# Attention scores by 64-row matmuls, with the first pass's causal mask added on TensorE

### Which function is being tuned?

```python
def mha(x, mask, Wi, bi, Wo, bo):
    qkv = x @ Wi.T + bi
    q, k, v = jnp.split(qkv, 3, axis=-1)          # each to (B, H, T, 8)
    scores = jnp.einsum('bhqd,bhkd->bhqk', q, k) / math.sqrt(HD)
    scores = scores + mask[None]                   # causal: -inf above the diagonal; plus ALiBi
    attn = jax.nn.softmax(scores, axis=-1)
    out = jnp.einsum('bhqk,bhkd->bhqd', attn, v)
    return out.transpose(0, 2, 1, 3).reshape(B, T, D) @ Wo.T + bo
```

### What was edited?

Every score matmul contracts over the 64 rows of its head, in both passes. Before, it contracted over all 128 partitions, with a query tile that holds zeros in the other head's half; those zero halves, their memset and one of three loads go. In the first pass the causal mask was added by VectorE in the same instruction as the maximum; now TensorE adds it, by two 64-row matmuls of 64 columns each on the diagonal block, and the maximum is a plain `tensor_reduce`. Chunks of at most 256 keys of two heads share a bank and a reduction, so a unit has 40 steps where it had 48 chunks; they keep the 48 half slots, every sixth of which stays empty. In the second pass the mask of a diagonal block is four matmuls of 64 columns in place of two of 128.

```diff
-P1_CHUNKS = [(i, h, c, 512 * c, min(512, P * (i + 1) - 512 * c))
-             for i in range(TB) for h in range(G) for c in range(1 + i // 4)]
+def first_pass():
+    steps = []
+    for i in range(TB):
+        for c in range(1 + i // 4):
+            n = min(512, P * (i + 1) - 512 * c)
+            pairs = ((0, 1),) if n <= 256 else ((0,), (1,))
+            steps += [(i, j, c, n, heads) for heads in pairs for j in range(2)]
+    return steps
...
+HALVES = 48
+STEP_AT = [k - k // 6 if k % 6 < 5 else None for k in range(HALVES)]
...
-        Qop = sb("Qop", [P, 2, 2, 2, T], BF16)
+        Qop = sb("Qop", [P, 2, 2, T], BF16)
...
-                for j in range(2):
-                    r = slice(ROWS * j, ROWS * j + ROWS)
-                    sp.dma_start(Qop[r, par, j, :, cols], qun[u, r, :, cols]).then_inc(c, 16)
+                sp.dma_start(Qop[:, par, :, cols], qun[u, :, :, cols]).then_inc(c, 16)
...
-            def p1_chunk(U, par, kb, nth, k, first=False):
+            def p1_step(U, par, kb, nth, k, first=False):
...
-                pe.matmul(PS[:, 5 + k % 2, 0:n], Qop[:, par, h % 2, h // 2, P * i:P * i + P],
-                          Kop[:, kb, h // 2, k0:k0 + n], start=True, stop=True).then_inc(S["s_p1"], 1)
+                r = slice(ROWS * j, ROWS * j + ROWS)
+                diagonal = 512 * c + n == P * (i + 1)
+                for e, a in enumerate(heads):
+                    last = pe.matmul(PS[:, 5 + k % 2, n * e:n * e + n], Qop[r, par, a, P * i:P * i + P],
+                                     Kop[r, kb, a, 512 * c:512 * c + n], start=True, stop=not diagonal)
+                    if diagonal:
+                        for side in range(2):
+                            at = n * e + n - P + ROWS * side
+                            last = pe.matmul(PS[:, 5 + k % 2, at:at + ROWS], mk1[r, side, :], idb[r, r],
+                                             start=False, stop=side == 1)
+                last.then_inc(S["s_p1"], 1)
...
                 for j in range(2):
-                    bank = PS[:, 2 * (c % 2) + j, :]
-                    last = pe.matmul(bank[:, 0:n], Kop[:, kb, a, P * kt:P * kt + P], Qop[:, par, j, a, q0:q0 + n],
-                                     start=True, stop=not DIAG[t])
-                    if DIAG[t]:
-                        last = pe.matmul(bank[:, 0:P], mk2[:, :], idb[:, :], start=False, stop=True)
+                    r = slice(ROWS * j, ROWS * j + ROWS)
+                    last = pe.matmul(PS[:, 2 * (c % 2) + j, 0:n], Kop[r, kb, a, P * kt:P * kt + P],
+                                     Qop[r, par, a, q0:q0 + n], start=True, stop=not DIAG[t])
+                if DIAG[t]:
+                    for side in range(2):
+                        for j in range(2):
+                            r = slice(ROWS * j, ROWS * j + ROWS)
+                            last = pe.matmul(PS[:, 2 * (c % 2) + j, ROWS * side:ROWS * side + ROWS], mk2[r, side, :],
+                                             idb[r, r], start=False, stop=side == 1)
...
             def maximum(U, par, k):
-                i, h, c, k0, n = P1_CHUNKS[k]
-                chunk = PS[:, 5 + k % 2, 0:n]
-                if k0 + n == P * (i + 1):
-                    wait_apart(dve, S["s_p1"], P1N * U + k + 1)
-                    dve.tensor_tensor_reduce(chunk, chunk, mkw[:, 512 - n:512], 1.0, -3.0e38, ALU.add, ALU.max,
-                                             mx[:, par, i, h, c:c + 1]).then_inc(S["s_p1m"], 1)
-                else:
-                    dve.wait_ge(S["s_p1"], P1N * U + k + 1)
-                    dve.tensor_reduce(mx[:, par, i, h, c:c + 1], chunk, AXX, ALU.max).then_inc(S["s_p1m"], 1)
+                i, j, c, n, heads = P1_STEPS[k]
+                dve.wait_ge(S["s_p1"], P1N * U + k + 1)
+                dve.tensor_reduce(mx[:, par, i, 2 * heads[0] + j:2 * heads[-1] + j + 1:2, c],
+                                  PS[:, 5 + k % 2, 0:n * len(heads)].rearrange("p (h n) -> p h n", n=n), AXX, ALU.max)\
+                    .then_inc(S["s_p1m"], 1)
```

More of the change, by code:

```diff
@@ L52 @@
 K_PARTS = ((slice(0, 1), slice(4, 6)), (slice(1, 4, 2),), (slice(2, 3),))
-P1_CHUNKS = [(i, h, c, 512 * c, min(512, P * (i + 1) - 512 * c))
-             for i in range(TB) for h in range(G) for c in range(1 + i // 4)]
-P1N = len(P1_CHUNKS)
-P1L = G * TB // 2
+def first_pass():
[6 more added lines that the diff above has]
+    return steps
+P1_STEPS = first_pass()
+P1N = len(P1_STEPS)
+P1L = sum(i < TB // 2 for i, *_ in P1_STEPS)
+HALVES = 48
+STEP_AT = [k - k // 6 if k % 6 < 5 else None for k in range(HALVES)]
 P2_JOBS = [(qh, kt, max(512 * qh, P * kt), 512 * (qh + 1) - max(512 * qh, P * kt))
@@ L129, in gelus_before, with build @@
     return UN // B - len(CHUNKS) + len(CHUNKS) * p
-def build(nc, x, cA, rA, cB, moe, router_w, rb_b2, fin, ident, identb, iota, mask, m2, kcon, qcon, out):
+def build(nc, x, cA, rA, cB, moe, router_w, rb_b2, fin, ident, identb, iota, m1, m2, kcon, qcon, out):
     with ExitStack() as ctx:
@@ L155, in build @@
         io8 = sb("io8", [P, E])
-        mkw = sb("mkw", [P, 512])
-        mk2 = sb("mk2", [P, P], BF16)
+        mk1 = sb("mk1", [P, 2, P], BF16)
+        mk2 = sb("mk2", [P, 2, P], BF16)
         mhalf = sb("mhalf", [P, 4])
@@ L275, in _ @@
                 sp.dma_start(xin[:, TB * h:TB * h + TB, :], xv[:, TB * h:TB * h + TB, :]).then_inc(S["c_x"], 16)
-            for dst, src in ((idf[:, :], ident), (idb[:, :], identb.bitcast(BF16)), (io8[:, :], iota), (mkw[:, :], mask),
-                             (mk2[:, :], m2.bitcast(BF16)),
+            for dst, src in ((idf[:, :], ident), (idb[:, :], identb.bitcast(BF16)), (io8[:, :], iota), (mk1[:, :, :], m1.bitcast(BF16)),
+                             (mk2[:, :, :], m2.bitcast(BF16)),
                              (rw[:, :], router_w),
@@ L302, in _ @@
             sp.wait_ge(S["c_con"], 64)
-            sp.wait_ge(S["s_ms"], 4)
             def load(u, par, kb, half):
@@ L329, in minus_max @@
                     r = ROWS * (h % 2) + 8 * 3 + 7
-                    sp.dma_start(Qop[r:r + 17:8, par, h % 2, h // 2, cols], mrow[3 * h:3 * h + 3, par, cols])\
+                    sp.dma_start(Qop[r:r + 17:8, par, h // 2, cols], mrow[3 * h:3 * h + 3, par, cols])\
                         .then_inc(c_m[par][half], 16)
@@ L425, in _ @@
             pool.memset(mx[:, :, :, :, :], -3.0e38).then_inc(S["s_ms"], 1)
-            pool.memset(Qop[:, :, :, :, :], 0.0).then_inc(S["s_ms"], 1)
-            pool.wait_ge(S["s_ms"], 4)
+            pool.wait_ge(S["s_ms"], 3)
             def rstd_of(idx, c):
@@ L719, in project @@
                 last.then_inc(S["s_full"], 1)
-            def p1_chunk(U, par, kb, nth, k, first=False):
-                i, h, c, k0, n = P1_CHUNKS[k]
+            def p1_step(U, par, kb, nth, k, first=False):
+                i, j, c, n, heads = P1_STEPS[k]
                 if k == 0:
-                    pe.wait_ge(c_ldl[par], 48 * (nth + 1))
+                    pe.wait_ge(c_ldl[par], 32 * (nth + 1))
                 if k == P1L:
-                    pe.wait_ge(c_ldr[par], 48 * (nth + 1))
+                    pe.wait_ge(c_ldr[par], 32 * (nth + 1))
                 if k >= 2 or not first:
                     pe.wait_ge(S["s_p1m"], P1N * U + k - 1)
-                pe.matmul(PS[:, 5 + k % 2, 0:n], Qop[:, par, h % 2, h // 2, P * i:P * i + P],
-                          Kop[:, kb, h // 2, k0:k0 + n], start=True, stop=True).then_inc(S["s_p1"], 1)
+                r = slice(ROWS * j, ROWS * j + ROWS)
[9 more added lines that the diff above has]
+                last.then_inc(S["s_p1"], 1)
             def p2_pair(U, par, kb, nth, c):
@@ L769, in phase @@
                     for s in range(SLOTS):
-                        if more:
-                            p1_chunk(U + 1, 1 - par, (j + 1) % 4, nth + par, 2 * s)
+                        if more and STEP_AT[2 * s] is not None:
+                            p1_step(U + 1, 1 - par, (j + 1) % 4, nth + par, STEP_AT[2 * s])
                         p2_pair(U, par, j, nth, s)
@@ L793, in phase @@
                                             y_piece(base + n, which, g0 + done.index(which), b, t)
-                        if more:
-                            p1_chunk(U + 1, 1 - par, (j + 1) % 4, nth + par, 2 * s + 1)
+                        if more and STEP_AT[2 * s + 1] is not None:
+                            p1_step(U + 1, 1 - par, (j + 1) % 4, nth + par, STEP_AT[2 * s + 1])
                         if s == 0 and not (f is None and j == 0):
@@ L820, in _ @@
             for k in range(P1N):
-                p1_chunk(0, 0, 0, 0, k, first=True)
+                p1_step(0, 0, 0, 0, k, first=True)
                 if k == 8:
@@ L830, in _ @@
                     pe.wait_ge(S["s_gT"], 1)
-                if k >= 24 and k % 6 == 0:
-                    j = (k - 24) // 6
+                if k >= 24 and k % 4 == 0:
+                    j = (k - 24) // 4
                     for t in range(4 * j, 4 * j + 4):
```

(19 more changed lines are left out.)

### Where does the old version spend its time?

One profiled execution on the slowest core, in us unless ns is written; L12 is line 12 of the kernel. 1 busy time (PEld: TensorE's weight loads), 2 busy tenths in 40 slices (PEclk: granted clock), 3 DMA queues, 4 the chain that ended last, 5 costly groups with the idle time before them and its releaser, 6 DMA issues.

```text
span 1676.2 us, 33128 instructions
## 1 busy us (share of the span) xinstructions
PE 1460.0 (87%) x9729; PEld 717.1 (43%) x9888; DVE 1131.6 (68%) x3539; ACT 1004.2 (60%) x1214; POOL 226.7 (14%) x400
## 2 busy tenths in 40 slices
PE   3689898999889998899988999799988999899984
PEld 2334343454435444353444544344443534344343
DVE  5667667776676765767677766577668666677725
ACT  2045775667666675567756676565756677566741
POOL 6001200121011300113001210013001120010001
PEclk8579999999999999999999999899999999999997
DMA  5101212112120301212121021201212121201010
GB/s 184 51 20 39 93 30 76 48 28 93 31 71 27 96 29 31 81 31 93 31 58 42 28 93 31 84 29 43 93 28 59 31 93 31 74 28 30 4 46 13
DMA packets 83691, 88.87 MB, mean 53 GB/s; under 512 B 9896, under 2 KB 76976, under 8 KB 83504
## 3 DMA queue, kind: packets, MB, share of 16 engines
q1 hardware_dynamic: 83504, 86.60, 17.4%
HBM read 54.32 MB, written 33.55 MB: 52 GB/s over the span
## 4 chain that ended last, share of the span: by engine, by line
PE 62%; issue 15%; DVE 13%; ACT 6%; DMA 1%; POOL 1%; DVEq 1%; SPq 0%; ACTq 0%; POOLq 0%
PE PS L755 14%; PE PS L730 13%; PE PS L692 11%; PE PS L741 9%; PE PS L683 8%; DVE PS L978 4%; DVE mx L982 2%; PE PS L713 2%; PE PS L744 2%; ACT PR L578 2%; DVE mx L978 2%; DVE acc L910 1%; ACT hb L560 1%; PE PS L717 1%; PE PS L661 1%
## 5 line engine op out<-in xcount | busy, mean ns | idle before, releaser
L578 ACT ACTIVATE PR<-PS 128x1024 f32<-128x1024 f32 (+3 forms) x768 | 612.2, 809 | 517.8 <-PE PS L744 313.9
L978 DVE CUSTOM_DVE_ANT_0 PS<-PS,mkw 128x128 f32<-128x128 f32 (+3 forms) x1024 | 502.9, 499 | 305.4 <-PE PS L730 286.7
L730 PE MATMUL PS<-Kop,Qop 128*128 128x128 bf16 (+2 forms) x1406 | 435.3, 334 | 98.9 <-DVE mx L978 64.3
L741 PE MATMUL PS<-Qop,Kop 128*128 128x512 bf16 (+3 forms) x1507 | 402.1, 329 | 40.5 <-ACT PR L578 17.5
L730 PEld LDWEIGHTS PS<-Kop,Qop 128*128 128x128 bf16 x1536 | 148.4, 98 | 576.7 <-DVE mx L978 278.2
L982 DVE TENSOR_REDUCE mx<-PS 128x1 f32<-128x512 f32 x512 | 351.4, 686 | 51.7 <-PE PS L730 48.8
L755 PE MATMUL PS<-PR,vbuf 128*32 128x512 f32 (+3 forms) x3072 | 331.2, 503 | 0.5 <-ACT PR L578 0.4
L744 PE MATMUL PS<-idb,mk 128*128 128x128 bf16 x1024 | 206.1, 222 | 1.5 <-DMA Qop<-mrow 1.0
L692 PE MATMUL PS<-wE,hb 128*128 128x128 f32 x1536 | 198.3, 280 | 9.4 <-ACT xnT L541 3.8
L692 PEld LDWEIGHTS PS<-wE,hb 128*128 128x128 f32 x1536 | 185.5, 193 | 26.8 <-ACT xnT L541 7.3
L741 PEld LDWEIGHTS PS<-Qop,Kop 128*128 128x128 bf16 x1536 | 150.8, 98 | 94.5 <-ACT PR L578 28.2
(11 more groups left out here) (77 smaller groups left out, 942.4 us busy)
## 6 DMA issues: line engine op xcount, KB each, us to landing
Qop<-qst SPq DMA_DIRECT2D x128, 128.0 KB, 2.8
Kop<-kst SPq DMA_DIRECT2D x64, 256.0 KB, 3.1
kst<-parts SPq DMA_DIRECT2D x32, 256.0 KB, 3.0
qst<-parts SPq DMA_DIRECT2D x16, 384.0 KB, 2.8
wE<-in_moe SPq DMA_DIRECT2D x8, 514.0 KB, 4.1
kst<-parts SPq DMA_DIRECT2D x32, 128.0 KB, 2.8
qst<-parts SPq DMA_DIRECT2D x16, 256.0 KB, 2.9
Qop<-mrow SPq DMA_DIRECT2D x256, 3.0 KB
```

The source lines that it names most:

```text
L578: act.activation(PR[:, c % 4, :, 0:n], PS[:, 2 * (c % 2):2 * (c % 2) + 2, 0:n], ACT.Exp)\
L730: pe.matmul(PS[:, 5 + k % 2, 0:n], Qop[:, par, h % 2, h // 2, P * i:P * i + P], Kop[:, kb, h // 2, k0:k0 + n], start=True, stop=True).then ...
L741: last = pe.matmul(bank[:, 0:n], Kop[:, kb, a, P * kt:P * kt + P], Qop[:, par, j, a, q0:q0 + n], start=True, stop=not DIAG[t])
L978: dve.tensor_tensor_reduce(chunk, chunk, mkw[:, 512 - n:512], 1.0, -3.0e38, ALU.add, ALU.max, mx[:, par, i, h, c:c + 1]).then_inc(S["s_p1m ...
```

### How fast was the old version?

| what | value |
|---|---|
| time, median of 3 runs | 1680.35 us |
| span of the profiled execution | 1676.2 us |
| TensorE busy, matmuls | 1460.0 us (87%), 9729 |
| VectorE busy | 1131.6 us (68%), 3539 |
| ScalarE busy | 1004.2 us (60%), 1214 |
| chain that ended last | PE 62%, issue 15%, DVE 13%, ACT 6% |
| the read of the accumulator after each masked maximum (L978) | 144.6 us, 1024 of 141 ns |
| from 200 to 400 us: TensorE, VectorE, ScalarE busy | 181.6, 140.1, 132.8 us |

### What was predicted before the run?

The prediction took TensorE to set the pace, busy for about nine tenths of the steady stretch. TensorE's own gain, returned waits and the opening first pass gave 1680 - 30 - 50 - 5 = 1595 us, range 1535 to 1650.

### Did it help?

Run time went down by 3.9%.

The changed kernel takes 1612.53 us (median of 3, 1611.84 to 1616.24) beside 1680.35 us before; the ratio is 0.9612 with a 95% interval of 0.9592 to 0.9631. The profiled execution spans 1610.0 us, 66.2 us less than before.

The account below looks back on a forecast made before the run.

Parts of the forecast that it names:

- Eight 32-column value matmuls in 1.00 us show that parts of the array work side by side, so two row halves will too; worth 115 us.: Second pass on TensorE: an unmasked score pair falls from 0.43 to about 0.24 us; 3.6 us per group, 115 us over 32.
- The first pass's masks cost 60 to 120 us on TensorE.: First pass on TensorE: 2048 added mask matmuls of 64 columns at 30 to 60 ns each, 60 to 120 us.
- Everything else on TensorE stays as it is.: TensorE's matmuls other than scores and masks: no change in their time was counted; the prediction gave no term for it.
- TensorE alone gains 30 us.: TensorE, second-pass gain less first-pass masks: between nothing and 55 us gained, taken as 30.
- VectorE gets lighter by about 200 us, as a masked maximum costs its 434 ns and another 141 ns for reading the accumulator.: VectorE's maxima: two heads fall from 1150 to 686 ns; about 6 us per group, 200 us of VectorE's 1132.
- Half of the 98 us of waits for maxima comes back.: TensorE's waits for VectorE's maxima, 64 us masked and 34 us plain: half returns, entered as 50 us.
- The opening first pass gains 5 us.: Opening first pass, said to be paced by VectorE: about 5 us gained.
- The strongest way to the other side, row halves that don't overlap, at 1735 us.: TensorE: exposed 64-row weight loads, 3072 additional matmuls at 50 ns, 154 us against 98 us of waits; about 1735 us; slower 0.10.

### Why was the prediction right in its sum and wrong in its steps?

Forecast were 1595 us, in a range of 1535 to 1650; measured were 1612.5 us. Of the forecast gain of 85 us, 68 us came.

The main cause of the gain: matmuls that contract over 64 rows and lie in opposite halves of the array run at the same time. With the two heads of each second-pass pair put on the same half and nothing else changed, the kernel took 1703.5 us, 91 us more than the changed one and 24 us more than before. At most 18 of these 91 us can be the clock's, as TensorE had the lower of its two levels for 197 us there and for 161 us in the changed kernel. That gain can only be kept because VectorE's maxima became lighter together with it: the 64-row matmuls alone, with the mask still in VectorE's maxima, took 1689.1 us, 10 us more than before, and with VectorE's plain maxima and no first-pass masks at all 1578.4 us.

- *Eight 32-column value matmuls in 1.00 us show that parts of the array work side by side, so two row halves will too; worth 115 us.* Right in its mechanism and a little low: without overlap in the pairs TensorE's scores took 136 us more. But the partner is often another than forecast. Only 76 of 363 pairs of 512 columns start together; mostly one of the two runs beside the first-pass score just before them, and such three scores take 602 ns where they took 821. First-pass steps overlap with each other too: two of 384 columns in opposite halves took 0.34 us together. All in all the scores with their masks fell from 689 to 532 us.
- *The first pass's masks cost 60 to 120 us on TensorE.* Right: 83 us, 40 ns each. Without them the kernel takes 1578.4 us, so their price in the end is 34 us: the scores with their masks fell by 45 us only, and TensorE stood 11 us longer.
- *Everything else on TensorE stays as it is.* This was taken for granted, and it is the step with the largest missing term. Score matmuls of 64 rows stand between 128-row matmuls of the feed-forward work, and each change costs about 95 ns. In the matmul records the last 128x128 f32 matmul before a score lasts 207 ns until the next start where it lasted 112, a 512-column score before such a matmul 307 ns where it lasted 216, and of a projection's two 512-column f32 matmuls the first lasts 533 ns where it lasted 485, and the second, before a score, 525 where it lasted 429. The matmuls that the change didn't touch went from 789 to 859 us, and in every run with 64-row scores they lie between 859 and 870 us, in those with 128-row scores between 789 and 792. Some 15 of the 70 us are the clock's, by an estimate: these matmuls spent 77 us in stretches at the lower level where they had spent 46, and a 128x128 f32 one takes 213 ns there in place of 112. That leaves some 55 us for the changes of rows. That the change of rows itself is the cause was measured by itself: 64-row masks put between 128-row scores cost 158 us more than 128-row masks of as many columns, 190 ns for each change there and back, at the same granted clock. The Trainium skill says in TensorEngine Tiling (Array Packing), Key Properties, that a change of tiling mode, not of the tile alone, drains TensorE. The traces agree, at about 95 ns each time.
- *TensorE alone gains 30 us.* The scores' 157 us less the others' 70 us make 87 us. The two misses, overlap with and within the first pass and changes of rows, pulled against each other.
- *VectorE gets lighter by about 200 us, as a masked maximum costs its 434 ns and another 141 ns for reading the accumulator.* Wrong: VectorE was busy 85 us less, and its maxima 96 us less (869 to 773 us). The forecast added durations that overlap. In the trace of before the read begins while the maximum still runs, and the next instruction begins together with the read, so that a masked maximum of 256 columns takes 350 ns from start to start and not 575. Two heads went from about 700 to about 607 ns, not from 1150 to 686.
- *Half of the 98 us of waits for maxima comes back.* Wrong; 93 us were left, and the time in which no matmul is under way even grew from 166 to 188 us. The 98 us were also split wrongly: 77 us of them were for masked maxima and 21 us for plain ones, not 64 and 34, as 12.5 us of waits of the second pass for masked ones were counted with the plain. With the mask and the maxima changed alone and 128-row scores the waits did fall to 54 us. But with the row halves overlapping TensorE reaches the next bank sooner, and with two full steps in a slot VectorE needs 2 x 607 ns. The forecast added the two gains as if they were independent. They share one loop: VectorE's work was the same in both kernels, and with TensorE's part shorter more of it showed, 93 us against 54. The Trainium skill states as much in TensorEngine Tiling (Array Packing), PSUM Bottleneck: tiling speeds up TensorE but not the emptying of PSUM, which can become the limit. The kernel with the 64-row matmuls alone agrees, with 160 us of waits.
- *The opening first pass gains 5 us.* Right: from its first score to the first score of the second pass 48.1 us before, 43.9 us after.
- *The strongest way to the other side, row halves that don't overlap, at 1735 us.* It didn't come, but with the overlap of the pairs taken away the kernel is indeed slower than before, at 1703.5 us.

That the sum came close was partly luck: an unforeseen gain (overlap with and within the first pass) stood against an unforeseen cost (70 us on the other matmuls, most of it changes of rows) and a gain that stayed out (waits, 50 us).

### What carries over to other kernels?

Two half-height matmuls in opposite row halves cost as much as one here, 0.39 us for 512 columns; look for the pairs that can be put side by side, and for the matmuls of another height that stand between them, since every change cost about 95 ns. What an instruction costs its engine is the distance to the next one's start, on VectorE as on TensorE: durations added up promised 200 us there, and 85 came. Before adding the gain of a faster producer to that of a faster consumer, ask which of them ends last in each slot: here one alone lost 10 us, the other alone won 33, and both won 68. A cost moved to the busier engine (the mask, 83 us of matmuls) can still pay: with 128-row matmuls throughout the kernel gained 33 us by it, though VectorE's busy time fell by only 74 us.

### What did the runs show of the hardware?

- A change between 128-row and 64-row matmuls, in either direction, adds 91 to 96 ns to the distance between starts in the changed kernel (112 to 207, 216 to 307, 28 to 120 ns), and about 100 ns where a 64-row mask follows a 128-row score (112 to 213 ns, means for 256 columns). Changes from and to the 32-column value matmuls cost as much already in the kernel before: a 512-column score before them lasts about 318 ns until the next start, where before another score it lasts 216 to 226.
- A 64-column, 64-row mask matmul in a run of its like costs 28 ns from start to start, with its own weight load; the load is hidden there.
- VectorE's read of the accumulator (141 ns) overlaps the end of the masked maximum and the next instruction: the read starts 350 ns after a 256-column maximum of 434 ns, and the next instruction, where one is ready, at the same time as the read (median distance 0 ns). A plain `tensor_reduce` of 512 f32 columns lasts 685 ns and takes 607 ns from start to start.
- TensorE's mean granted clock was 0.963 of full before and 0.950 after, and in the profiled executions 0.939 to 0.950 with 64-row scores against 0.963 to 0.972 with 128-row scores:

```profile
core 0: 1610.0 us, clock 0.950
```

  As the clock has two levels, 2.4 and 1.2 GHz, this is 2 x 0.050 x 1610 = 161 us at the lower one after, and 2 x 0.037 x 1676 = 124 us before. At most half of these 37 us, some 18 us, can be lost by it. Why kernels with 64-row scores are granted less was not tried.
